# Attention with MoE gates: turned row maxima go through ScalarE and GpSimd, and two pairs of heads share one accumulator

**Profile.** One profiled execution on the slowest core, in us unless ns is written; L12 is line 12 of the kernel. 1 busy time (PEld: TensorE's weight loads), 2 busy tenths in 40 slices (PEclk: granted clock), 3 DMA queues, 4 the chain that ended last, 5 costly groups with the idle time before them and its releaser, 6 DMA issues.

```text
span 744.6 us, 15995 instructions
## 1 busy us (share of the span) xinstructions
PE 670.9 (90%) x6500; PEld 190.8 (26%) x6500; DVE 665.7 (89%) x796; ACT 609.2 (82%) x1132; POOL 145.2 (19%) x119
## 2 busy tenths in 40 slices
PE   4489989999999799999999789999999999999993
PEld 1222222222222223322222223332222222222322
DVE  4877999999999887999999787899999999999577
ACT  4455979999999688799999677889999999999890
POOL 3455000000001146770000122944000110000000
PEclk9688999999999999999999899999999999999997
DMA  3515000000001100032001200005000210000020
GB/s 104 181 32 192 26 26 27 27 27 21 24 24 58 46 27 27 2 125 98 28 27 59 58 25 3 27 26 197 27 27 27 81 33 29 22 24 14 5 83 29
DMA packets 22062, 36.20 MB, mean 49 GB/s; under 512 B 5193, under 2 KB 9321, under 8 KB 21989
## 3 DMA queue, kind: packets, MB, share of 16 engines
q1 hardware_dynamic: 18068, 22.14, 9.7%
q0 software_dynamic: 3920, 13.04, 5.2%
HBM read 18.60 MB, written 16.11 MB: 47 GB/s over the span
## 4 chain that ended last, share of the span: by engine, by line
PE 44%; DVE 40%; ACT 8%; issue 6%; POOL 2%; DVEq 0%; POOLq 0%; ACTq 0%
DVE NM L791 35%; PE PV L499 18%; PE ST L484 15%; ACT PT L650 5%; PE MX L445 3%; ACT E L663 2%; PE ST L555 1%; PE ST L549 1%; DVE stats L874 1%; PE PV L452 1%; PE MX L583 1%; PE MX L593 1%; POOL ONN L1128 1%; PE MX L563 1%; PE MX L576 1%
## 5 line engine op out<-in xcount | busy, mean ns | idle before, releaser
L650 ACT ACTIVATE PT<-ST 128x512 f32<-128x512 f32 x1024 | 557.6, 597 | 78.8 <-PE ST L484 67.0
L791 DVE TENSOR_REDUCE NM<-MX 128x1 f32<-128x1024 f32 x512 | 588.8, 1218 | 35.8 <-PE MX L445 35.7
L499 PE MATMUL PV<-PT,VA 128*32 128x256 f32 x4096 | 327.9, 392 | 10.3 <-ACT E L663 10.3
L445 PE MATMUL MX<-STK,STQ 62*128 62x512 bf16 x1024 | 310.1, 388 | 26.3 <-DVE NM L791 19.7
L484 PE MATMUL ST<-STQ,STK 64*128 64x512 bf16 x1024 | 316.4, 383 | 3.1 <-ACT PT L650 3.0
L499 PEld LDWEIGHTS PV<-PT,VA 128*32 128x32 f32 x4096 | 81.5, 108 | 226.0 <-issue 120.1
L484 PEld LDWEIGHTS ST<-STQ,STK 64*128 64x128 bf16 x1024 | 61.2, 94 | 204.9 <-ACT PT L650 179.3
L445 PEld LDWEIGHTS MX<-STK,STQ 62*128 62x128 bf16 x1024 | 58.0, 94 | 49.4 <-DVE NM L791 40.2
L1115 POOL DMA_DIRECT2D ON<-head_sums x6 | 3.3, 550 | 288.6 <-DMA head_sums<-E 159.8
L1079 POOL TENSOR_TENSOR RN<-N,half_neg 128x64 f32<-128x64 f32 x4 | 42.2, 10562 | 28.0 <-ACT N L680 28.0
L663 ACT COPY E<-PV 128x512 f32<-128x512 f32 x32 | 18.9, 592 | 1.7 <-PE PV L499 1.7
(11 more groups left out here) (128 smaller groups left out, 281.2 us busy)
## 6 DMA issues: line engine op xcount, KB each, us to landing
STQ<-q_parts SPq DMA_DIRECT2D x62, 96.0 KB
STK<-k_parts SPq DMA_DIRECT2D x62, 96.0 KB
q_parts<-QB POOLq DMA_DIRECT2D x9, 256.0 KB, 2.7
q_parts<-QB POOLq DMA_DIRECT2D x3, 768.0 KB, 4.7
k_parts<-KB POOLq DMA_DIRECT2D x9, 256.0 KB, 3.1
k_parts<-KB POOLq DMA_DIRECT2D x3, 768.0 KB, 6.3
head_sums<-E SPq DMA_DIRECT2D x124, 18.0 KB
STQ<-NB SPq DMA_DIRECT2D x128, 2.0 KB
```

The costliest lines, as they stand in the source:

```text
L445: done = nc.tensor.matmul(MX[:, use % 2, here], STQ[rows, pm % BUFS, qt * 128:(qt + 1) * 128], STK[rows, pm % BUFS, here], start=True, sto ...
L499: last = nc.tensor.matmul(PV[32 * g:32 * g + 32, cols], VA[:, p // PAIRS, v:v + 32], PT[:, s % 2, j, cols], start=(s == 0 and part == 0), ...
L650: nc.scalar.activation(PT[:, s % 2, j, :], st_bank(use), ACT.Exp).then_inc(st_taken, 1)
L791: nc.vector.tensor_reduce(NM[:, pm % 2, c:c + 1], MX[:, use % 2, :], AX.X, ALU.max, negate=True)\
```

**Old kernel.**

- time, median of 3: 749.53 us (747.16 to 750.99)
- profiled execution: time, span: 746.41 us, 744.6 us
- busy: PE, DVE, ACT, POOL: 670.9, 665.7, 609.2, 145.2 us
- chain that ended last, by engine: PE 44%, DVE 40%, ACT 8%, issue 6%, POOL 2%
- exponentials (ACT, L650, 1024): 557.6 us busy, mean 597 ns
- row maxima (DVE, L791, 512): 588.8 us busy, mean 1218 ns; idle before 35.8 us
- copies of PV to E (ACT, L663, 32): 18.9 us busy, mean 592 ns; PE idle before PV, released by them: 10.3 us
- turns (PE, L465, 32): 8.9 us busy, mean 277 ns
- 500 to 640 us (no work between steps for most of it): busy PE, DVE, ACT: 134.20, 137.11, 130.56 of 140 us
- POOL third part of k (L1061, 128x1024): mean 2133 ns
- POOL inverse norms (L1079, 128x64): mean 10562 ns

**Reference program.**

```python
x = x + attn(layernorm(x))     # softmax(q k^T / sqrt(8)) v, then Wo, bo
# second layer, on layernorm(x)
q = (q / norm(q) + query_embedding) * softplus(temperature)
h = softmax(q k^T / sqrt(8)) v
g = softmax(h Wr^T + br); top 3 of 15 kept; sw = softmax(h Ws^T + bs)
x = x + (h * (2 sw0 * sw0 + 2 sw1 * sum(3 * kept g))) Wp^T + bp
```

**Modification.**

- The turned maxima of pairs 1 to 31 go into the ST ring instead of the MX ring. ScalarE copies them to TM (16x128), and GpSimd makes both bf16 parts. VectorE does this for pair 0 alone.
- PV takes the sums of two pairs, at different rows, by blocks of values that are padded with 16 columns of zeros; it is copied to E once for two pairs (the last two pairs have a copy each), 17 copies in all. The number of value matmuls stays.
- Squares of q, and the first and second parts of k of layer 2, go from ScalarE to GpSimd. GpSimd serves the turns at given places between its other work, and the inverse norms are made in quarters.
- Of row maxima that are made four matmuls at a time, the order is now by head.

```diff
@@ numbering of banks @@
             if s == TURN_STEP and p + 1 < ALL_PAIRS:
-                MX_USE["turn", p + 1] = len(MX_USE)
+                ST_USE["turn", p + 1] = len(ST_USE)
@@ TensorE @@
             def turn_maxima(pm):
-                use = MX_USE["turn", pm]
-                pe.wait_ge(mx_taken, max(use - 1, MX_USE["row", pm, TILES - 1, 1] + 1))
-                nc.tensor.transpose(mx_bank(use)[0:2 * TILES, 0:128], NM[:, pm % 2, :], w["ident"]).then_inc(mx_ready, 1)
+                pe.wait_ge(mx_taken, MX_USE["row", pm, TILES - 1, 1] + 1)
+                if pm == 0:
+                    to, full = mx_bank(MX_USE["turn", 0]), mx_ready
+                else:
+                    use = ST_USE["turn", pm]
+                    pe.wait_ge(st_taken, use - SCORE_BANKS + 1)
+                    to, full = st_bank(use), st_ready
+                nc.tensor.transpose(to[0:2 * TILES, 0:128], NM[:, pm % 2, :], w["ident"]).then_inc(full, 1)
@@ values @@
-                    if s == 0:
-                        wait(pe, evac, p)
+                    if s == 0 and starts_unit(p):
+                        wait(pe, evac, unit_of(p))
...
-                    v = (p % PAIRS) * VPAIR + (hh * TILES + s) * VROW
+                    v = (p % PAIRS) * VPAIR + (hh * TILES + s) * VBLOCK + (VPAD if starts_unit(p) else 0)
@@ rows made four matmuls at a time @@
-                        for hh, kh in ((0, 0), (1, 0), (0, 1), (1, 1)):
+                        for hh, kh in ((0, 0), (0, 1), (1, 0), (1, 1)):
@@ ScalarE @@
+                    if s == TURN_STEP and p + 1 < ALL_PAIRS:
+                        take_turn(p + 1)
...
-                    if s == 0 and p > 0:
+                    if s == 0 and p > 0 and ends_unit(p - 1):
                         copy_out(p - 1)
...
+            def take_turn(pm):
+                use = ST_USE["turn", pm]
+                act.wait_ge(st_ready, use + 1)
+                wait(act, nm_ready, pm - 2)
+                nc.scalar.copy(TM[:, pm % 2, :], st_bank(use)[0:2 * TILES, 0:128]).then_inc(st_taken, 1)
...
-                if name == "squares":
-                    act_taken(act, "q", g, n)
-                    nc.scalar.activation(SQ[:, here], QT[:, here], ACT.Square).then_inc(sq_act, 1)
-                elif name == "k first":
-                    act_taken(act, "k", g, n)
-                    nc.scalar.copy(KB[:, 2, here], KT[:, here]).then_inc(k_first, 1)
@@ VectorE @@
             def pair(p):
                 for s in range(TILES):
-                    if s == TURN_STEP and p + 1 < ALL_PAIRS:
-                        split_maxima(p + 1)
@@ GpSimd @@
+            def turns(upto):
+                for pm in range(last_turn[0] + 1, upto + 1):
+                    u = pm % 2
+                    pool.wait_ge(st_taken, ST_USE["turn", pm] + 1)
+                    wait(pool, ld_m[u], 64 * (pm // 2))
+                    nc.gpsimd.tensor_scalar(NB[:, u, 0, :], TM[:, u, :], 1.0, 1.0, ALU.mult, ALU.mult).then_inc(nm_first, 1)
+                    pool.wait_ge(nm_first, pm + 1)
+                    nc.gpsimd.tensor_tensor(NB[:, u, 1, :], TM[:, u, :], NB[:, u, 0, :], ALU.subtract).then_inc(nm_ready, 1)
+                last_turn[0] = upto
@@ GpSimd, queries2 @@
+                for n in range(2):
+                    here = slice(n * HALF, (n + 1) * HALF)
+                    act_taken(pool, "q", g, n)
+                    nc.gpsimd.tensor_tensor(SQ[:, here], QT[:, here], QT[:, here], ALU.mult).then_inc(sq_ready, 1)
+                turns(after + 3)
                 act_taken(pool, "n", g, 0)
                 for half in range(2):
                     few = slice(half * TILES * H // 2, (half + 1) * TILES * H // 2)
-                    then(nc.gpsimd.tensor_tensor(RN[:, few], N2[:, few], half_neg[:, few], ALU.pow))
+                    for quarter in range(2 * half, 2 * half + 2):
+                        part = slice(quarter * TILES * H // 4, (quarter + 1) * TILES * H // 4)
+                        then(nc.gpsimd.tensor_tensor(RN[:, part], N2[:, part], half_neg[:, part], ALU.pow))
+                        if quarter == 2:
+                            turns(after + 4)
...
+                then(nc.gpsimd.tensor_scalar(KB[:, 2, :], KT[:, :], 1.0, 1.0, ALU.mult, ALU.mult))
+                then(nc.gpsimd.tensor_tensor(KR[:, :], KT[:, :], KB[:, 2, :], ALU.subtract))
+                then(nc.gpsimd.tensor_scalar(KB[:, 1, :], KR[:, :], 1.0, 1.0, ALU.mult, ALU.mult))
+                nc.gpsimd.tensor_tensor(KB[:, 0, :], KR[:, :], KB[:, 1, :], ALU.subtract).then_inc(k_third, 1)
                 dve_taken(pool, "r", g, 1)
...
                 then(nc.gpsimd.tensor_tensor(QR[:, :], QT[:, :], QB[:, 0, :], ALU.subtract))
+                turns(after + 5)
```

More of the change, by code:

```diff
@@ L34 @@
 VROW = DH + 1
-VPAIR = 2 * TILES * VROW
+VPAD = 16
+VBLOCK = VPAD + VROW
+VPAIR = 2 * TILES * VBLOCK
+SHARED = ALL_PAIRS - 2
+UNITS = SHARED // 2 + 2
 TURN_STEP = 5
@@ L78 @@
 _plan()
-K_SECOND = 12
 SUMS_STEP, SUMS_AT = 6, [PAIRS, 2 * PAIRS, 3 * PAIRS]
@@ L85, in later, with unit_of, ends_unit, starts_unit @@
     return (p + (s + steps) // TILES, (s + steps) % TILES)
+def unit_of(p):
+    return p // 2 if p < SHARED else SHARED // 2 + p - SHARED
+def ends_unit(p):
+    return p >= SHARED or p % 2 == 1
+def starts_unit(p):
+    return p >= SHARED or p % 2 == 0
+def stores_ahead(unit):
+    return sum(64 * (2 if u < SHARED // 2 else 1) for u in range(unit % 2, unit, 2))
 def at_step(work, p, s):
@@ L103, in due @@
     return [(1 + i // TILES, i % TILES) for i in range(done, done + FIRST_STEPS[p][s])]
+GATES_AT = (ALL_PAIRS - 1, 1)
 ACT_KINDS, DVE_KINDS = ("t", "q", "n", "k"), ("v", "y", "r", "z")
@@ L181, in moe_attention_program @@
         RH = sb("RH", [128, S])
-        VA = sb("VA", [128, SEGMENTS, PAIRS * VPAIR + 32])
+        VA = sb("VA", [128, 2, PAIRS * VPAIR + 32])
         STQ = sb("STQ", [128, BUFS, S], BF16)
@@ L187, in moe_attention_program @@
         NM = sb("NM", [128, 2, 2 * TILES])
+        TM = sb("TM", [2 * TILES, 2, 128])
         NB = sb("NB", [2 * TILES, 2, 2, 128], BF16)
@@ L244, in moe_attention_program @@
         mx_ready, mx_taken = sem("mx_ready"), sem("mx_taken")
-        nm_first = sem("nm_first")
+        nm_first, nm_ready = sem("nm_first"), sem("nm_ready")
         pv_done, evac = sem("pv_done"), sem("evac")
@@ L254, in moe_attention_program @@
         k_first, k_rest, k_second = sem("k_first"), sem("k_rest"), sem("k_second")
-        v_ready, sq_act = sem("v_ready"), sem("sq_act")
+        v_ready, sq_ready = sem("v_ready"), sem("sq_ready")
         rn_ready = sem("rn_ready")
@@ L279, in turned @@
         def turned(eng, pm):
-            eng.wait_ge(mx_taken, MX_USE["turn", pm] + 1)
+            if pm == 0:
+                eng.wait_ge(mx_taken, MX_USE["turn", 0] + 1)
+            else:
+                eng.wait_ge(nm_ready, pm)
         G_STEPS, G_BEFORE = 18, 5
@@ L291, in values_of @@
         def values_of(g, t):
-            return VA[:, g, 0:PAIRS * VPAIR].rearrange("p (j e k d) -> p j e k d", e=2, k=TILES, d=VROW)\
-                [:, :, :, t, 0:DH].rearrange("p j e d -> p (j e) d")
+            return VA[:, g % 2, 0:PAIRS * VPAIR].rearrange("p (j e k d) -> p j e k d", e=2, k=TILES, d=VBLOCK)\
+                [:, :, :, t, VPAD:VPAD + DH].rearrange("p j e d -> p (j e) d")
         def st_bank(use):
@@ L354, in store_result @@
             def store_result(p):
+                u = unit_of(p) % 2
                 for hh in range(2):
                     for qh in range(2):
-                        g = 2 * hh + qh
-                        sp.dma_start(os_[2 * p + hh:2 * p + hh + 1, qh], E[32 * g:32 * g + VROW, p % 2, :])\
-                          .then_inc(e_store[p % 2], 16)
+                        at = 32 * (2 * hh + qh) + (0 if starts_unit(p) else VPAD)
+                        sp.dma_start(os_[2 * p + hh:2 * p + hh + 1, qh], E[at:at + VROW, u, :])\
+                          .then_inc(e_store[u], 16)
             def pair(p):
@@ L369, in pair @@
                     load(p + 2, ld_st[(p + 2) % BUFS])
-                if p > 0:
-                    sp.wait_ge(evac, p)
+                if p > 0 and ends_unit(p - 1):
+                    sp.wait_ge(evac, unit_of(p - 1) + 1)
+                    if not starts_unit(p - 1):
+                        store_result(p - 2)
                     store_result(p - 1)
@@ L408, in _ @@
             for u in range(2):
-                sp.wait_ge(e_store[u], 64 * (ALL_PAIRS // 2 - u))
+                sp.wait_ge(e_store[u], stores_ahead(UNITS - 1 + (u != (UNITS - 1) % 2)))
             heads = slice(H * (SEGMENTS - 1), H * SEGMENTS - 2)
@@ L497, in values @@
                     g = 2 * hh + half
-                    v = (p % PAIRS) * VPAIR + (hh * TILES + s) * VROW
-                    last = nc.tensor.matmul(PV[32 * g:32 * g + 32, cols], VA[:, p // PAIRS, v:v + 32],
-                                            PT[:, s % 2, j, cols], start=(s == 0 and part == 0),
```

(81 more changed lines are left out.)

**Forecast.** VectorE was taken to set the pace of undisturbed pairs, with TensorE and ScalarE close behind. The sum was 749.5 - 14 - 2 + 4 = 737.5 us, between 728 and 747.

**Outcome.** Faster: a run takes 3.5% less time than it did.

| | before | after |
|---|---|---|
| time, median | 748.91 us (747.16 to 750.99, 4 runs) | 722.59 us (721.66 to 723.26, 4 runs) |
| ratio, 95% interval | 1 | 0.9654 (0.9629 to 0.9679) |
| profiled execution: time, span | 746.41, 744.6 us | 721.66, 719.9 us |

The account below looks back on a forecast made before the run.

Parts of the forecast that it names:

- three terms of the sum: Whole kernel: 14 us gained in undisturbed pairs, 2 us in the others, 4 us given back for late rows.
- VectorE's split of the turned maxima sets the pace of a pair: Pairs between layer boundaries: 18.1 us of maxima, the split's 0.27 + 0.28 us and bubbles make VectorE's 19.19 us period.
- 0.6 us would be gained in each undisturbed pair: Pairs away from layer boundaries: 0.6 us gained in each of some 24, 14 us in all.
- floors of 18.1 us for VectorE and 18.3 us for TensorE: Undisturbed pairs after the change: VectorE 18.1 us, or TensorE about 18.3 us with the turn and remaining waits.
- the other pairs would give 2 us, TensorE being full there: Pairs outside the some 24 undisturbed ones: 2 us gained in all, as TensorE is full already.
- the longer way through ScalarE and GpSimd would make the rows late and give back 4 us: Turn to landed rows: copy and GpSimd add perhaps 0.5 us, under 3 us remains for landing; 4 us given back.
- sharing the sums halves TensorE's wait for the copy of PV: TensorE at the copy of PV: half of its waits, 10.3 us in all, go away.

**Why the prediction missed the time, though not the direction.**

The forecast was 737.5 us, the time 722.6 us. What limits the kernel was read rightly; three terms of the sum were not. Between the two profiled executions, 24.7 us apart, the pairs with hardly any work of the next layer between their steps (19 of them) gained 16.2 us, where 14 us had been counted. The start, the layer boundaries and the end gained 11.2 us, where 2 us had been counted: this is the largest error. And 2.8 us were lost behind the boundaries, where 4 us had been given back for another reason.

1. **That VectorE's split of the turned maxima sets the pace of a pair: right, and it is the main cause.** With only the turn put back (transpose into VectorE's ring of two banks, both parts made by VectorE) the kernel took 744.2 us, that is 21.7 us of the 26.3 us; by the ratios to the kernel before, measured beside each, it is 2.5% of 3.5%. A pair with a copy of PV and no other work took 19.20 us with it and 18.44 us without it. About half of that is the two instructions on VectorE: made there from a copy of the turned tile in SBUF, they cost 0.38 us in such pairs. The other half came with the bank. While the turned tile lay in one of two, TensorE waited 0.40 us for the other, and the scores that follow in its program came late. From the first instruction of the split to the next maximum VectorE needed 0.78 us so, 0.20 us of it waiting for TensorE, and 0.45 us with the copy in SBUF. The place of the split between the maxima changed together with the bank, and no run separates the two.

2. **That 0.6 us would be gained in each undisturbed pair (one without such other work): too small, from its own numbers.** The text had found floors of 18.1 us for VectorE and 18.3 us for TensorE under a period of 19.19 us, that is 0.9 us, and then counted 0.6 us. The pairs fell to 18.05 us without and 18.44 us with a copy of PV, 18.25 us in the mean: a gain of 0.94 us, the floors as forecast, with 16 maxima at 18.2 us on a VectorE that no longer waits. The count is little more than the 0.55 us of the two instructions. VectorE's wait at the turn, 0.20 us, and half a copy of PV, 0.19 us, were left out; with them it is 0.94 us. It was counted for some 24 pairs; the 19 mostly undisturbed ones gained 0.85 us each.

3. **That the other pairs would give 2 us, TensorE being full there: wrong, and the largest error.** The start gave 2.2 us, each of the two layer boundaries (four pairs each) 4.3 us, and the end 0.4 us. TensorE was near full, not full: from 250 to 300 us, at the first boundary of the kernel before, it was busy for 46.4 us of 50 us. The gain at the start is for the most part not the turn's doing: with the turn back on VectorE the second pair's maxima still came 21.9 us after the first pair's, against 24.1 us before and 22.3 us after. The first maxima, made by head, no longer arrive in bursts. Timelines of VectorE between the writes of these two, of the kernel before and then of the kernel after:

```profile
53.44 2.35 DVE L791 TENSOR_REDUCE NM<-MX 128x1 f32<-128x1024 f32 x2 [0.56 <-PE MX L445]
56.50 2.36 DVE L791 TENSOR_REDUCE NM<-MX 128x1 f32<-128x1024 f32 x2 [0.71 <-PE MX L445]
59.89 2.36 DVE L791 TENSOR_REDUCE NM<-MX 128x1 f32<-128x1024 f32 x2 [1.03 <-PE MX L445]
```

```profile
52.27 7.00 DVE L813 TENSOR_REDUCE NM<-MX 128x1 f32<-128x1024 f32 x6
```

   Two maxima took 2.9 to 3.4 us with their wait, and now six take 7.00 us in one go. That the order did it is read from these lines; it wasn't run alone. At the boundaries, the three pairs with most of the extra work took 70.59 us before, 68.43 us after, and still 68.75 to 68.89 us with the turn back on VectorE, so there it is the other parts of the change, with ScalarE's casts and squares on GpSimd among them. Which of them was not taken apart. The other half of the 4.3 us lies in the first pair of each boundary, in which the chain goes through values that are stored to memory and loaded again (25.9 to 23.7 us, and 29.3 to 27.1 us). This pair took between 23.7 and 29.4 us from kernel to kernel, and the cause of that spread stays open.

4. **That the longer way through ScalarE and GpSimd would make the rows late and give back 4 us: wrong; another thing gave some of it back, and that the size is near is luck.** From the transpose to the first write took 562.35 to 563.81 = 1.46 us before and 525.73 to 527.20 = 1.47 us after: VectorE had come to its split 0.86 us after the transpose, behind a running maximum, and that wait paid for the detour. The rows of the undisturbed pairs were in time. What came late was the load of k for a later pair: it was issued while GpSimd stored q and k of the second layer, 3 MB together, and took 9.35 us, and 9.11 us at the second boundary. In the kernel before, the stores of q had been issued by 330.9 us and those of k only by 335.7 us; in the new order of GpSimd's work both are issued together, from 319.5 to 324.4 us. With the stores of k issued some 12 us earlier, ahead of the scaling of q, the kernel took 715.7 us, 6.9 us less; 5.8 us of it came back in the two pairs that had waited for a late load and the pairs before them, and no engine waits for a load there any more. The Trainium skill, DMA: Bandwidth & Descriptors, section Queues, rings and completion order, says that each DMA engine takes turns between the queues that have work for it, a packet at a time. No run here shows the order of packets; what the trace shows is that in that stretch the 768 KB store of k, too, took longer, 9.4 us from issue to landing against 6.2 us in the kernel before.

5. **That sharing the sums halves TensorE's wait for the copy of PV: right,** from 10.3 to 5.0 us, and a copy costs a pair 0.38 us (18.44 against 18.06 us). But with a copy for every pair again the whole took 724.7 us, only 2.1 us more, within the uncertainty of the comparison. The mostly undisturbed pairs lost 3.0 us there, and the two pairs around one of the late loads became shorter by 1.7 us.

**What to carry to other kernels.**

A small instruction on the engine that sets the pace can cost more than its own time when its operand takes a slot in a short ring (here 0.76 to 0.83 us a pair, against 0.38 us for the instructions alone): read at that place what every engine waits for, and count those waits to the gain. If floors of all engines come out of the rows, let the sum go down to the highest of them, without a discount of no source. And when work moves to an engine that also issues DMAs, look at what its stores now meet: here the order of two stores was worth a quarter of the whole change.

**What the runs showed of the hardware that was not expected.**

A cast of 16x128 float32 to bf16 took VectorE 204 ns from SBUF and 268 ns from PSUM, 64 ns less, while the same step took GpSimd 288 ns from SBUF, and the subtraction 418 ns against VectorE's 278 ns. The Trainium skill, VectorE: DVE Perf Modes, section The TRN2 errata, lists for VectorE 58 cycles besides the elements for a copy from SBUF to SBUF and 120 from PSUM, 62 more, which at its 0.96 GHz is an estimate of 65 ns. The traces agree for the cast, if both casts move as many elements in a cycle, which no run here shows. For the subtraction they don't: it took 279 ns with the turned tile in SBUF and 278 ns with it in PSUM.

An inverse norm on GpSimd (a power, 128 partitions) took 10.56 us for 64 columns and 5.44 us for 32, so that cutting it in two cost 0.3 us and let a turn in between.
